# Causal attention with the row of maxima copied by ScalarE, additions shared out by head, and earlier projections

### What does this kernel compute?

```python
h = _layernorm(x) * (1 + ca) + sa
x = x + ga * attn(h)                      # the part that is changed
x = x + gb * ffn(_layernorm(x) * (1 + cb) + sb)   # six windowed layers, untouched

def attn(x):                              # 16 heads of 64
    xn = layernorm(x) * gamma + beta
    q, k, v = xn @ Wq, *split(xn @ Wkv, 2)
    q, k = apply_rope(pos, q) * SCALE, apply_rope(pos, k)
    sim = where(causal_mask, neg, einsum('bhid,bhjd->bhij', q, k))
    out = einsum('bhij,bhjd->bhid', softmax(sim), v)
    return merge_heads(out) @ Wo
```

### What was edited?

ScalarE copies the row of maxima in place of DVE, and the row's step comes one key block earlier. Which of the 16 blocks DVE adds is set for each head of a group (7, 5, 4 and 7 blocks) where it was 5 for every head; GpSimd adds the others. The projections come two steps earlier while the splits stay at their steps. The total is made at block 3 (before: 1), the denominator and its inversion at block 4 (before: 3 and 4), and all that follows it comes one block later. The inverse is kept in the two halves of GpSimd's `keysum`, where it was one tile of its own, and `pt` has seven buffers.

```diff
-PT_BUFFERS = 6
+PT_BUFFERS = 7
-BY_VECTOR = [kb in (0, 3, 6, 9, 12) for kb in range(KB)]
+VECTOR_ADDS = [(0, 2, 4, 7, 9, 11, 13), (0, 3, 6, 9, 12), (0, 4, 8, 12), (0, 2, 4, 6, 9, 12, 14)]
+BY_VECTOR = [[kb in adds for kb in range(KB)] for adds in VECTOR_ADDS]
-MAX_AT = [(1, 2, 4, 5, 7, 8, 9, 10), (1, 2, 4, 5, 7, 8, 9, 10), (1, 2, 4, 5, 7, 8, 9, 10), (3, 4, 6, 7, 9, 10, 11, 12)]
-ROW_AT = [13, 13, 13, 13]
-PROJECT_AT = [7, 12, 18, 23, 27]
-SPLIT_LAG = 3
-DEN_AT = 3
+MAX_AT = [(1, 2, 4, 5, 7, 8, 9, 10), (1, 2, 4, 5, 7, 8, 9, 10), (1, 2, 4, 5, 7, 8, 9, 10), (4, 5, 6, 7, 8, 9, 10, 11)]
+ROW_AT = [12, 12, 12, 12]
+PROJECT_AT = [5, 10, 16, 21, 25]
+SPLIT_LAG = 5
+DEN_AT = 4
...
-            at[1].append(("total", n - 1))
+            at[DEN_AT - 1].append(("total", n - 1))
             at[DEN_AT].append(("den", n - 1))
-            at[DEN_AT + 1].append(("invert", n - 1))
+            at[DEN_AT].append(("invert", n - 1))
             at[DEN_AT + 2].append(("divide", n - 1))
...
-        rden = sb("rden1", [P, CH])
+        rden = [keysum[False][:, i, :] for i in range(2)]
...
                 if first and n >= 2:
-                    gp.wait_ge(totals, n - 1)
+                    gp.wait_ge(ots_ready, n - 1)
...
+            def row(h):
+
+                n = SLOT_NO["row", h]
+                act.wait_ge(slot_full, n + 1)
+                act.wait_ge(pads_ready, 1)
+                if h >= BUFFERS:
+                    act.wait_ge(scores_full, KB * (h - BUFFERS + 1))
+                nc.scalar.activation(qm[h % BUFFERS][DH:DH + 1, :], slot(n)[DH:DH + 1, 0:CH], ACT.Copy).then_inc(emptied["row"], 1)
+
             def invert(h):
                 act.wait_ge(slot_full, n + 1)
-                if h:
-                    act.wait_ge(ots_ready, h)
-                nc.scalar.activation(rden[:, Q0:CH], slot(n)[:, Q0:CH], ACT.Ln).then_inc(emptied["den"], 1)
+                nc.scalar.activation(rden[h % 2][:, Q0:CH], slot(n)[:, Q0:CH], ACT.Ln).then_inc(emptied["den"], 1)
...
-            def row(h, n):
-                v.wait_ge(slot_full, n + 1)
-                if h >= BUFFERS:
-                    v.wait_ge(scores_full, KB * (h - BUFFERS + 1))
-                nc.vector.tensor_copy(qm[h % BUFFERS][DH:DH + 1, :], slot(n)[DH:DH + 1, 0:CH]).then_inc(emptied["row"], 1)
```

More of the change, by code:

```diff
@@ L139, in summed_by @@
 def summed_by(vector, n, kb):
-    mine = [a == vector for a in BY_VECTOR]
-    return n * sum(mine) + sum(mine[:kb])
+    return sum(a == vector for h in range(n) for a in BY_VECTOR[h % GROUP]) + sum(a == vector for a in BY_VECTOR[n % GROUP][:kb])
 def layer_weights(keep):
@@ L335, in add_keys @@
             def add_keys(n, kb):
-                if BY_VECTOR[kb]:
+                mine = BY_VECTOR[n % GROUP]
+                if mine[kb]:
                     return
@@ L340, in add_keys @@
                 gp.wait_ge(pt_ready, KB * n + kb + 1)
-                first = kb == BY_VECTOR.index(False)
+                first = kb == mine.index(False)
                 if first and n >= 2:
-                    gp.wait_ge(totals, n - 1)
+                    gp.wait_ge(ots_ready, n - 1)
                 if not first:
@@ L418, in exponentials @@
                     act.wait_ge(pt_used, before + 1)
-                    by = BY_VECTOR[before % KB]
+                    by = BY_VECTOR[before // KB % GROUP][before % KB]
                     act.wait_ge(summed[by], summed_by(by, before // KB, before % KB + 1))
@@ L435, in invert @@
                 act.wait_ge(slot_full, n + 1)
-                if h:
-                    act.wait_ge(ots_ready, h)
-                nc.scalar.activation(rden[:, Q0:CH], slot(n)[:, Q0:CH], ACT.Ln).then_inc(emptied["den"], 1)
+                nc.scalar.activation(rden[h % 2][:, Q0:CH], slot(n)[:, Q0:CH], ACT.Ln).then_inc(emptied["den"], 1)
                 act.wait_ge(emptied["den"], h + 1)
-                nc.scalar.activation(rden[:, Q0:CH], rden[:, Q0:CH], ACT.Exp, scale=-1.0).then_inc(rden_ready, 1)
+                nc.scalar.activation(rden[h % 2][:, Q0:CH], rden[h % 2][:, Q0:CH], ACT.Exp, scale=-1.0).then_inc(rden_ready, 1)
             for kind, *args in STEPS1:
@@ L444, in _ @@
                     exponentials(*args)
+                elif kind == "row":
+                    row(*args)
                 elif kind == "invert":
@@ L664, in maxima @@
                         .then_inc(max_ready, 1)
-            def row(h, n):
-                v.wait_ge(slot_full, n + 1)
-                if h >= BUFFERS:
-                    v.wait_ge(scores_full, KB * (h - BUFFERS + 1))
-                nc.vector.tensor_copy(qm[h % BUFFERS][DH:DH + 1, :], slot(n)[DH:DH + 1, 0:CH]).then_inc(emptied["row"], 1)
             def add_keys(h, kb):
-                if not BY_VECTOR[kb]:
+                if not BY_VECTOR[h % GROUP][kb]:
                     return
@@ L677, in add_keys @@
                 v.wait_ge(pt_ready, KB * h + kb + 1)
-                if kb == BY_VECTOR.index(True):
+                if kb == BY_VECTOR[h % GROUP].index(True):
                     if h >= 2:
@@ L697, in divide @@
                 v.wait_ge(pt_used, KB * (h + 1))
-                nc.vector.tensor_tensor(ots[:, h % 2, Q0:CH], out_bank(h)[:, Q0:CH], rden[:, Q0:CH], ALU.mult).then_inc(ots_ready, 1)
+                nc.vector.tensor_tensor(ots[:, h % 2, Q0:CH], out_bank(h)[:, Q0:CH], rden[h % 2][:, Q0:CH], ALU.mult).then_inc(ots_ready, 1)
             def output(h, n):
@@ L736, in _ @@
                     split(*args)
-                elif kind in ("project", "max", "row", "out"):
-                    {"project": project, "max": maxima, "row": row, "out": output}[kind](*args, SLOT_NO[step1])
+                elif kind in ("project", "max", "out"):
+                    {"project": project, "max": maxima, "out": output}[kind](*args, SLOT_NO[step1])
             v.wait_ge(emptied["out"], HEADS // 2)
```

### What did one profiled run look like?

The page is one execution under the profiler, slowest core; times in us unless marked ns, Lnnn a source line. Parts: engine busy times, 40 slices in busy tenths (PEclk is TensorE's granted clock), DMA queues, the critical chain, the costliest instruction groups (busy, mean ns, idle before and its releaser), DMA issues. The chain is left out here.

```text
span 1217.0 us, 17630 instructions; the slowest of 8 cores (1208.6 to 1217.0 us)
## 1 busy us (share of the span) xinstructions
PE 994.6 (82%) x5604; PEld 669.1 (55%) x5604; DVE 814.4 (67%) x1418; ACT 595.1 (49%) x1256; POOL 460.6 (38%) x466
## 2 busy tenths in 40 slices
PE   5659878988898789986798888888888888886875
PEld 2335436443554355534475766666676676674753
DVE  2856765677557745645677788788877767864572
ACT  3413323433343333434564767557676576564552
POOL 1214663367345725543342334233232332321230
PEclk9959889988998989997998999999999899877895
DMA  7173125312531252306000012004003002100000
GB/s 192 34 166 69 27 71 107 66 26 63 106 65 27 54 115 62 111 1 182 1 1 1 1 46 78 1 2 122 1 2 121 2 1 73 50 1 1 1 2 5
DMA packets 31579, 62.53 MB, mean 51 GB/s; under 512 B 7584, under 2 KB 17022, under 8 KB 27518
## 3 DMA queue, kind: packets, MB, share of 16 engines
q1 hardware_dynamic: 31488, 61.40, 20.3%
HBM read 29.79 MB, written 0.13 MB: 25 GB/s over the span
## 5 line engine op out<-in xcount | busy, mean ns | idle before, releaser
L421 ACT ACTIVATE pt<-ps 128x460 f32<-128x460 f32 (+3 forms) x256 | 128.6, 520 | 278.2 <-PE ps L545 230.4
L347 POOL TENSOR_TENSOR keysum<-pt,keysum 128x460 f32<-128x460 f32 (+3 forms) x160 | 181.8, 1136 | 115.7 <-ACT pt L421 103.0
L659 DVE TENSOR_REDUCE mpart<-ps 128x1 f32<-128x1024 f32 (+3 forms) x128 | 140.8, 1118 | 111.3 <-PE ps L519 88.9
L1090 POOL TENSOR_TENSOR rot<-parts 128x192 f32<-128x192 f32 (+6 forms) x192 | 113.4, 594 | 248.1 <-DVE qk L1356 125.9
L1347 DVE SCALAR_TENSOR_TENSOR parts<-ps,qkcols,shared_c 128x224 f32<-128x224 f32 (+12 forms) x384 | 140.4, 411 | 93.9 <-ACT square L1114 80.5
L1098 POOL TENSOR_TENSOR probs<-probs,rden_l 96x1024 f32<-96x1024 f32 (+4 forms) x50 | 86.7, 1735 | 180.4 <-DVE rden_l L1378 180.4
L544 PE MATMUL ps<-qx,kx 128*128 128x460 f32 (+3 forms) x256 | 118.1, 461 | 31.8 <-DVE qm L670 29.9
L1199 PE MATMUL ps<-xa,shared_b 128*128 128x224 f32 (+12 forms) x384 | 109.8, 371 | 37.9 <-DVE parts L1347 18.8
L563 PE MATMUL ps<-pt,vv 128*64 128x460 f32 (+3 forms) x512 | 117.4, 570 | 0.0
L1206 PE MATMUL ps<-square,pairones 128*128 128x224 f32 (+12 forms) x384 | 103.4, 354 | 2.6 <-DVEq L1390 1.3
L519 PE MATMUL ps<-kx,qx 128*128 128x512 f32 (+3 forms) x256 | 85.4, 420 | 23.1 <-DMA km<-shared_a 9.8
(11 more groups left out here) (148 smaller groups left out, 1781.3 us busy)
## 6 DMA issues: line engine op xcount, KB each, us to landing
kx<-shared_a SPq DMA_DIRECT2D x24, 256.0 KB, 3.1
kx<-shared_b SPq DMA_DIRECT2D x24, 256.0 KB, 3.4
km<-shared_a SPq DMA_DIRECT2D x24, 256.0 KB, 4.0
shared_b<-in_Wqkv SPq DMA_DIRECT2D x6, 1024.0 KB, 6.7
shared_a<-in_turned SPq DMA_DIRECT2D x6, 1024.0 KB, 10.0
qx<-shared_c SPq DMA_DIRECT2D x64, 64.0 KB, 2.9
wv_l<-in_Wqkv SPq DMA_DIRECT2D x6, 512.0 KB, 11.3
wo_l<-in_Wo SPq DMA_DIRECT2D x6, 512.0 KB, 12.5
```

The costliest lines, as they stand in the source:

```text
L347: nc.gpsimd.tensor_tensor(out, new, old, ALU.mult if first else ALU.add).then_inc(summed[False], 1)
L421: nc.scalar.activation(pt[:, (KB * n + kb) % PT_BUFFERS, q], score_bank(x)[:, q], ACT.Exp, scale=DH ** -0.5).then_inc(pt_ready, 1)
L659: nc.vector.tensor_reduce(mpart[:, h % 2, i, k:k + 1], slot(n)[:, 0:k1 - k0], AX.X, ALU.max)\
L1090: nc.gpsimd.tensor_tensor(rot[:, tile_no(p, i) % TILE_BUFFERS, 0:cols], parts[:, t % TILE_BUFFERS, 0, 0:cols], parts[:, t % TILE_BUFFERS, ...
```

### How long did it take before?

| | before |
|---|---|
| median of 3 executions | 1221.29 us (1218.31 to 1298.82) |
| the profiled execution: time, span | 1218.8 us, 1217.0 us (cores 1208.6 to 1217.0) |
| granted TensorE clock, mean by core | 0.907 to 0.916 |
| PE busy | 994.6 us (82%) |
| DVE busy | 814.4 us (67%) |
| ACT busy | 595.1 us (49%) |
| POOL busy | 460.6 us (38%) |

### What was expected?

The prediction took TensorE's path to bound the causal attention, its waits being the gain: 33 us saved less 8 gives 25, less 3 for growing waits gives 22 us (1.8%), so 1199 us, between 1181 and 1217.

### What happened to the run time?

Run time went down by 2.5%.

The changed kernel took 1189.81 us (median of 4 executions, 1186.18 to 1213.11) against 1219.8 us before. The ratio of the two is 0.9751, with a 95% interval of 0.9708 to 0.9793. The one execution of 1213 us, like one of 1299 us before, belongs to a slower state that part of a chip falls into at times; the ratio leaves such executions out.

What follows compares the result with a forecast made beforehand.

Steps and rivals of the forecast that it cites:

- TensorE's waits are what there is to gain, and the longest is the one for the copied row: Causal attention: path runs through TensorE; longest wait is each head's first score matmul, 29.9 us in 16 waits.
- The copy's move to ScalarE and one score block between save 22 us: Row copy in attention heads: about 0.55 us on mostly idle ScalarE; 0.5 us a head left, 22 us saved.
- the cause named first: Copied row's wait: latency and DVE's queue, to be relieved by moving the copy to ScalarE; within the 22 us.
- The inversion directly behind the denominator saves 8 of 9.4 us: Denominator steps: inversion frees its slot before the second maxima step that needs it; 8 of 9.4 us saved.
- Projections moved away from the output step save 3 us: Output step in the attention: moving projections away from it saves some 3 of 5.0 us of waits.
- The 5.2 us wait for the maxima may double, and the denominator adds 3 us, 8 us in all against the gain: Earlier rows leave maxima less time, 5.2 us may double; denominator one block behind the total may add 3 us.
- Three us off for other waits that grow: TensorE's other waits: 3 us taken off because they grow when it runs closer to its suppliers.
- The way named for the other side: Heads with seven additions: DVE's queue delays last maxima, every row matmul stands 3.6 us; about 1241 us, slower chance 0.04.

### Why was the prediction right on the time and wrong on its sum?

**The main cause of the 30 us is where three steps stand in the sequence, not who does them.** With the denominator's steps (total at block 3, denominator and inversion at block 4), the row at block 12 and the maxima during the fourth head of each group at blocks 4 to 11 (3 to 12 before), and DVE still copying the row, the kernel took 1184.6 us, 0.9732 of the kernel before (0.9654 to 0.9811); the whole change took 1189.8 us, 0.9751 (0.9708 to 0.9793). Undone alone in the changed kernel, the denominator's blocks cost the whole gain (1221.6 us), the row's and maxima's blocks 25 us of it (1214.7 us). The parts are not additive: the denominator's blocks alone gave 12 us (1206.9). How much of the second set is the row's and how much the fourth heads' maxima's was not run apart. With both put back, a wait of 13.2 us for a transfer at those maxima appeared in the trace, beside 3.8 us more at the row. Added to the denominator's blocks alone, the two took 14.3 us off the row's waits on one core and 7.5 us off those for the transfer. Storing the inverse in GpSimd's sums went with the denominator's blocks; it was never tried apart, but with it kept and the old blocks back the gain was gone (1221.6 us). The remaining parts, ScalarE's copy, the earlier projections, the seventh buffer and the shared-out additions, were not needed: without all of them the time was no longer, and in the profiled executions the heads ended some 10 us earlier (505.6 to 508.8 us over the cores, against 515.7 to 521.4).

*TensorE's waits are what there is to gain, and the longest is the one for the copied row.* Right: that wait went from 29.9 to 9.9 us. But its mean of 1.9 us hid two kinds: six rows of 16 waited 3.2 to 3.6 us, in heads with projections, and ten about 1 us.

*The copy's move to ScalarE and one score block between save 22 us.* The size fits the 20 us that the trace shows, but the cause named first was the wrong one. ScalarE's copy alone made the kernel slower, 1232.0 us: the row's waits fell to 14.7 us, and the projection's work on DVE and GpSimd then held up the exponentials (16.3 us of waits) and the next projections (9.2 us) instead. With the copy put back on DVE the changed kernel took 1194.5 us, and its heads ended no later (513.4 to 519.4 us over the cores, against 515.7 to 521.4). What takes the copy out from behind a projection is its place: at block 12 it comes ahead of that block's projection, and a wait of 3.56 us became one of 0.28.

*The inversion directly behind the denominator saves 8 of 9.4 us.* Right in kind and small in size: the 9.4 us went, the kernel with these blocks alone gained 12, and without them the rest of the change gained nothing, as the total at block 1 then waited 9.0 us for GpSimd's additions besides (3.0 in the kernel before).

*Projections moved away from the output step save 3 us.* That wait of 5.0 us went, but it also went in the trace with the denominator's blocks alone, which move the output step too. With the projections put back the changed kernel took 1189.5 us, the same. Moved alone they cost 18 us (1236.4), as GpSimd's additions fell behind and ScalarE waited 31.9 us for them where it had waited 6.4.

*The 5.2 us wait for the maxima may double, and the denominator adds 3 us, 8 us in all against the gain.* Neither came: the wait for the combined maxima was 4.2 us, and that for the total 3.1 us as before.

*Three us off for other waits that grow.* This is the step of the sum that failed. Three waits for a projection's slot (9.1 us), 6.4 us more for exponentials and 9.2 us more for maxima that hold a slot (5.4 + 4.9 + 4.0 = 14.3 where it was 5.1) make about 25 us. Against that the waits for the row, the inversion and the output step lost about 34 us. Idle time of TensorE in the heads fell by only 15 us on one core.

*Missing from the sum: the clock.* On that core the heads were 24.2 us shorter. The other 9 us are TensorE's busy time, 385.6 to 376.3 us, at a mean granted clock of 0.98 in place of 0.94 (1.00 is 2.4 GHz, 0.50 is 1.2 GHz). Six waits of over 3 us became two, and slices of 5 us with a mean clock below 0.9 went from 16 to 7. The Trainium skill (TensorE: Matmul & The Clock Gate, section "HAM oscillation — how this bites in real kernels") puts the cost of a stretch at the lower level at its length times (1 - 1.2/2.4). By that page an estimate from the mean clocks is 0.06 x 445.5 - 0.02 x 421.3 = 18 us; the trace has 9 us of busy time, and the trace decides. A part of each lower stretch is waiting, in which no matmul runs slower (one slice at 0.68 has TensorE busy for 2.78 of 5 us); whether that is the whole difference is not shown.

So 1199 us, within 1181 to 1217, held the measured 1189.8 us because two errors in the sum, new waits taken too small and the clock left out, partly cancelled. That is luck in part: the time came out faster by over 2%, to which the prediction gave less chance (0.42) than to staying within 2% (0.54). The way named for the other side, seven additions in DVE's queue delaying every row, did not occur: the row matmuls waited 4.2 us for maxima in all, at most 1.5 at once. Five additions in every head with six buffers took 1196.2 us, with an interval that holds the whole change's ratio.

### What carries over to other kernels?

When several engines walk one sequence of steps, a short step that another engine needs should stand ahead of long work on the same engine in that sequence; moving it by one block can do more than moving it to another engine, which leaves the backlog to hit the next consumer. Test a bundle of parts both ways, each alone and each undone: here two parts that looked reasonable cost over 1% alone and showed no gain clear of noise in the whole, and the largest part gave 12 us alone where undoing it cost 32. In a sum of waits, put a term for the waits that take their place, and look at TensorE's busy time for what the clock adds.

### What did the runs show of the hardware?

A wait of some 3 us cost TensorE more than its length here. On core 0 of the kernel before, a wait of 3.56 us ended at 132.2 us; the slices of 5 us from 130 and 135 us have a granted clock of 0.68 and 0.64, and only the next 1.00 again. A score matmul (L545, 66x460) behind the wait took 0.59 us, and one at a clock of 1.00 took 0.37. After two shorter waits close together, 1.22 us for the maxima until 198.1 us and 1.01 us for the row until 199.6 us, the clock was lower as well:

```profile
195.00:200.00 5.00, 2.77 (x19) 1.77 (x16) 2.69 (x5) 0.66 (x2) 1.20 (x3) 1.00 0.44 92
200.00:205.00 5.00, 5.00 (x19) 3.54 (x18) 0.95 (x2) 1.88 (x3) 0.00 (x0) 0.66 0.95 197
```

A copy of a single partition was no cheaper than work of like length on all of them: 512 elements of one partition out of PSUM took DVE 689 ns, and multiplying 512 elements on each of 128 partitions, also out of PSUM, took it 680 to 684 ns. On ScalarE the copy took 588 ns, and an exponential of 460 elements on 128 partitions 553 ns.
